# Linear-attention encoder with a gated network: the order of work in the head, where the second tile of tokens comes in

## The chip, the cores and the metric

The kernel runs on all 8 cores of one Trainium2 chip, one batch of 1024 tokens on each, with no exchange between the cores. The time is the device time of the slowest core in microseconds, as the median of several runs. The profile is one execution, taken on the slowest of its cores.

## The reference

The reference normalizes each token of 128 features, sends it through four encoder layers with linear attention, adds the result back, and then runs a gated network with two hidden layers. Cut to the part that is worked on here (the start of layer 0):

```python
x = L0_attn_x_in                                # (8, 1024, 128)
h = _layernorm(x)                               # norm of the input, no scale
x = math.sqrt(d) * h + _sinusoidal_pos_emb(t, d)
for i in range(4):                              # encoder layer
    h = _layernorm(x, ln1_s[i], ln1_b[i])
    q, k, v = h @ Wq + bq, h @ Wk + bk, h @ Wv + bv
    qp, kp = elu(q) + 1, elu(k) + 1             # 16 heads of 8
    kv, ksum = einsum(kp, v), sum(kp)           # over all 1024 tokens
    x = x + (qp @ kv / (qp @ ksum)) @ Wo + bo
    x = x + relu(_layernorm(x, ln2_s[i], ln2_b[i]) @ W1 + b1) @ W2 + b2
```

## The kernel before

The 1024 tokens are worked on as 2 tiles of 512, or 4 segments of 256 (segments 0 and 1 are tile 0, segments 2 and 3 are tile 1). The activations `xc` lie with features on partitions and tokens along the row. Each engine runs an order of instructions written out by hand; semaphores are the only link between engines, so an instruction waits for its releasers and everything behind it in its engine's order waits too.

The head brings a segment `s` in as follows.

- `dve_stats0`, `dve_aggregate0` (VectorE) take mean and variance of each token; `act_rs0` (ScalarE) makes the row scale by a logarithm (L423) and an exponential (L425); `dve_norm0` (VectorE, L241, two instructions) writes the normalized tokens.
- `pe_transpose0` (TensorE, L557) transposes them into the PSUM bank `EMBED[s]`, and `dve_embed` (VectorE, L248) adds the position embedding into `xc`.
- `act_square` (ScalarE, L454), `pe_var` (TensorE, L593, the variance sum over the features), `act_ln_var` (L460) and `act_rstd` (L465) make the layer norm's scale in a bank `VAR`.
- `dve_hi` (L324) multiplies and rounds to the high part, `dve_full` (L334) writes the full product, and `lo` subtracts the two to the low part (on GpSimd at L341 for segments 0 to 2, on VectorE for segment 3). Products on TensorE are sums of three: high by high weights, high by low weights, low by high weights.
- `pe_kv_hi` (L607, L608) and `pe_kv_lo` (L616) make keys and values of a segment, `pe_q_hi` (L632, L633) and `pe_q_lo` (L639) the queries of a tile, and `pe_kvsum` (L649) the sums over all tokens.

Weights are folded with the layer norm's scale and shift: `folds` (ScalarE for layer 0, GpSimd for layer 1) writes the small fold matrices, `pe_fold` (L581) multiplies and `dve_fold_add` (VectorE, L301) adds the biases. `pe_fold(0, 1)` uses bank 5, and that is also the bank of the queries of tile 1 (`Q[1]`), so `pe_q_hi(0, 1)` waits for `dve_fold_add(0, 1)`; the fold itself waits until segment 3's embedding add has read bank 5. `pe_warm_up` (L551) are products of ones into a bank that nobody reads. `pool_mean` (L804) negates the token means for use near the end of the kernel. ScalarE takes the keys and values out of PSUM (`act_key` L471, `act_value` L477), and VectorE finishes the keys (`dve_kp`, L351) and queries (`dve_qp`).

On TensorE the order before is: variance sums of segments 0 and 1, warm-ups, transposes 2 and 3, `kv_hi` 0, variance sum 2, `kv_hi` 1, `kv_lo` 0, variance sum 3, `kv_lo` 1, the queries of tile 0, the second fold, and then tile 1's products. On VectorE the norms of segments 2 and 3 come ahead of the high part of segment 0. All loads are issued by SP at the start and are not touched.

Of the kernel before, what the change touches and what calls it, by code (L numbers as in the profile page):

```python
# [69 lines left out]
def encoder_ffn(nc, x, consts, embed, wpack, vecs, brow, fpack, out):  # L70
    with ExitStack() as ctx:
# [1090 lines left out]
        with nc.Block() as block:  # L1162
# [47 lines left out]
            @block.gpsimd  # L1210
            def _(pool):
                pool.memset(ones[:, :], 1.0).then_inc(ones_set, 1)
                pool_eye()
                pool.memset(v[:, :, D:D + 2], 1.0).then_inc(v_set, 1)
                pool.memset(half_neg[:, :], -0.5)
                pool.memset(eps[:, :], EPS_LN)
                pool_final_shift()
                plus(pool, 0)
                pool_qkv_lo(0)
                folds(pool, 1)  # L1220
                pool_mean()
                for l in range(L):
                    new = f_slots(l - 1) if l > 0 else ()
                    lo(pool, 2 * l, 0)
                    lo(pool, 2 * l, 1)
                    lo(pool, 2 * l, 2)
                    pool_centre(l)
                    if l == 0:
                        pool_w1_lo(0)
                    pool_w2_lo(l)  # L1230
                    pool_f_lo(new[2:])
                    pool_square(2 * l + 1, 2)
                    pool_square(2 * l + 1, 3)
                    lo(pool, 2 * l + 1, 0)
                    lo(pool, 2 * l + 1, 1)
                    lo(pool, 2 * l + 1, 2)
                    lo(pool, 2 * l + 1, 3)
                    if l < L - 1:
                        pool_qkv_lo(l + 1)
                        if l < L - 2:  # L1240
                            folds(pool, l + 2)
                            plus(pool, l + 2)
                        pool_w1_lo(l + 1)
                        pool_f_lo(f_slots(l)[:2])
                pool_square(S, 2)
                pool_rf(2)
                pool_rf(3)
                pool_ru(2)
                gate_lo(pool, 0, 0)
                gate_lo(pool, 0, 1)  # L1250
                pool_ru(3)
                pool_rx(2)
                pool_rx(3)
                gate_lo(pool, 1, 1)
                pool_ry(0)

            @block.scalar
            def _(act):
# [8 lines left out]
                act_ln_var(0, 0)  # L1267
                for l in range(L):
                    act_rstd(2 * l, 0)
                    if l == 0:  # L1270
                        act_rs0(2)
                        act_rs0(3)
                    act_ln_var(2 * l, 1)
                    act_rstd(2 * l, 1)
                    if l == 0:
                        act_square(0, 2)
                    act_ln_var(2 * l, 2)
                    act_square(2 * l, 3)
                    act_rstd(2 * l, 2)
                    act_ln_var(2 * l, 3)  # L1280
                    act_key(l, 0)
                    act_rstd(2 * l, 3)
                    act_value(l, 0)
                    act_key(l, 1)
                    act_value(l, 1)
                    act_q(l, 0)
                    act_key(l, 2)
                    act_value(l, 2)
                    if l == 0:
                        act_w1_hi(0)  # L1290
                    act_key(l, 3)
                    act_value(l, 3)
                    act_q(l, 1)
                    if l == 0:
                        act_constants()
                    act_w2_hi(l)
                    if l > 0:
                        act_f_hi(f_slots(l - 1)[2:])
                    act_ln_den(l, 0)
                    act_rz(l, 0)  # L1300
                    act_ln_den(l, 1)
                    act_ln_den(l, 2)
                    act_rz(l, 1)
                    act_ln_den(l, 3)
                    act_rz(l, 2)
                    act_rz(l, 3)
                    n = 2 * l + 1
                    act_square(n, 0)
                    act_square(n, 1)
                    act_ln_var(n, 0)  # L1310
                    act_rstd(n, 0)
                    act_ln_var(n, 1)
                    act_rstd(n, 1)
                    act_ln_var(n, 2)
                    act_rstd(n, 2)
                    act_ln_var(n, 3)
                    act_rstd(n, 3)
                    if l < L - 1:
                        act_qkv_hi(l + 1)
                    act_relu(l, 0)  # L1320
                    act_relu(l, 1)
                    if l < L - 1:
                        act_w1_hi(l + 1)
                        act_f_hi(f_slots(l)[:2])
                        act_square(n + 1, 0)
                        act_square(n + 1, 1)
                        act_ln_var(n + 1, 0)
                        act_square(n + 1, 2)
# [49 lines left out]
            def _(dve):  # L1378
# [14 lines left out]
                dve_stats0(3)  # L1393
                dve_aggregate0(2)
                dve_aggregate0(3)
                dve_norm0(2)
                dve_norm0(3)
                for l in range(L):
                    new = f_slots(l - 1) if l >= 1 else ()
                    old = f_slots(l - 2) if l >= 2 else ()  # L1400
                    if l > 0:
                        dve_add_ffn(l - 1, 2)
                        dve_row_sums(l)
                        dve_hi(2 * l, 0)
                        dve_full(2 * l, 0)
                        dve_hi(2 * l, 1)
                        dve_add_ffn(l - 1, 3)
                        dve_full(2 * l, 1)
                        dve_low_max(old[2:3])
                    else:  # L1410
                        dve_hi(0, 0)
                        dve_full(0, 0)
                        dve_embed(2)
                        dve_embed(3)
                        dve_hi(0, 1)
                        dve_full(0, 1)
                    dve_hi(2 * l, 2)
                    dve_full(2 * l, 2)
                    dve_low_max(old[3:])
# [103 lines left out]
            def _(pe):  # L1523
# [8 lines left out]
                pe_var(0, 0)  # L1532
                pe_var(0, 1)
                pe_warm_up(6, HEAD_WARM)
                pe_transpose0(2)
                pe_transpose0(3)
                for l in range(L):
                    if l == 0:
                        pe_kv_hi(0, 0)
                    pe_var(2 * l, 2)  # L1540
                    if l > 0:
                        pe_kv_hi(l, 0)
                    pe_kv_hi(l, 1)
                    pe_kv_lo(l, 0)
                    pe_var(2 * l, 3)
                    pe_kv_lo(l, 1)
                    if l == 0:
                        pe_q_hi(0, 0)
                        pe_q_lo(0, 0)
                        pe_fold(0, 1)  # L1550
                    pe_kv_hi(l, 2)
                    if l > 0:
                        pe_q_hi(l, 0)
# [108 lines left out]
```

## Time and profile before

| | |
|---|---|
| median of 3 runs | 181.2 us (181.16 to 181.77) |
| span of the profiled execution, slowest core | 179.6 us |
| spans of the 8 cores | 178.4 to 179.6 us |
| TensorE busy | 168.3 us (94%) |
| VectorE busy | 138.1 us (77%) |
| ScalarE busy | 128.9 us (72%) |
| GpSimd busy | 79.7 us (44%) |

The span runs from the first to the last instruction of the core; the time of a run lies a little above it. A share of busy time is a mean over stages that are limited by different engines.

### The profile page before, as it was taken

What the parts mean: (1) busy time and instruction counts of PE and PEld (TensorE: products, weight loads), DVE (VectorE), ACT (ScalarE), POOL (GpSimd) and SP (SyncE); (2) the same over time, 40 slices, a digit from 0 to 9 for tenths busy, and PEclk for the clock granted to TensorE, in tenths of its full rate; (3) what the DMA queues carried; (4) which work ended last, traced back from release to release, by engine and by line L of the source; (5) the groups of instructions that cost most, each with busy time, mean ns of one, the idle gap of its engine ahead of it and who ended that gap; (6) DMA issues with size and microseconds to landing.
All of it is one profiled execution on the core that took longest, in us unless ns stands there. A gap on an engine that the chain in (4) does not pass through costs nothing.

```text
span 179.6 us, 3155 instructions; the slowest of 8 cores (178.4 to 179.6 us)
## 1 busy us (share of the span) xinstructions
PE 168.3 (94%) x986; PEld 143.7 (80%) x986; DVE 138.1 (77%) x348; ACT 128.9 (72%) x326; POOL 79.7 (44%) x110
## 2 busy tenths in 40 slices
PE   7698999999999999999999999999699799999990
PEld 7587878989787989887989875999678488888890
DVE  6675978787888798988898978898699474665374
ACT  2365867787797786887786877657883299999663
POOL 2364084776674777674727653501167220000030
PEclk9999999999999999999999999999999999999999
DMA  5899805000006000000000000000000000000002
GB/s 97 254 287 327 302 0 177 1 4 0 2 0 175 5 0 0 0 5 0 0 0 4 0 0 0 2 4 0 5 0 0 0 0 4 0 0 0 0 25 97
DMA packets 2905, 7.98 MB, mean 44 GB/s; under 512 B 452, under 2 KB 1220, under 8 KB 2760
## 3 DMA queue, kind: packets, MB, share of 16 engines
q1 hardware_dynamic: 2744, 7.75, 14.3%
q8 instruction: 9, 0.15, 0.3%
q14 instruction: 8, 0.07, 0.1%
q10 hardware_dynamic: 144, 0.02, 0.1%
HBM read 7.25 MB, written 0.52 MB: 43 GB/s over the span
## 4 chain that ended last, share of the span: by engine, by line
PE 77%; DVE 8%; ACT 7%; DMA 3%; issue 2%; POOL 1%; DVEq 0%; ACTq 0%; POOLq 0%
PE bank L910 9%; PE bank L915 9%; PE bank L593 8%; PE bank L699 4%; PE bank L649 4%; PE bank L700 4%; PE bank L708 4%; PE bank L677 4%; PE bank L622 4%; PE bank L624 4%; PE bank L623 4%; PE bank L581 4%; PE bank L658 3%; DMA vec<-vecs 3%; PE bank L616 2%
## 5 line engine op out<-in xcount | busy, mean ns | idle before, releaser
L341 POOL TENSOR_TENSOR hlo<-hf,hhi 127x256 fp32r<-127x256 f32 x28 | 20.5, 740 | 12.2 <-DVE hf L334 11.2
L460 ACT ACTIVATE bank<-bank 128x256 f32<-128x256 f32 x32 | 11.7, 365 | 12.5 <-PE bank L593 12.1
L529 POOL TENSOR_TENSOR wlo<-wall,whi 128x512 fp32r<-128x512 f32 (+1 forms) x12 | 14.3, 1196 | 13.6 <-ACT whi L439 13.6
L393 DVE SCALAR_TENSOR_TENSOR alo<-bank,ahi 128x512 fp32r<-128x512 f32 x32 | 19.7, 680 | 0.1
L324 DVE TENSOR_TENSOR hhi<-xc,bank 127x256 fp32r<-127x256 f32 x32 | 13.4, 418 | 7.7 <-ACT bank L465 7.4
L593 PE MATMUL bank<-sq,ones 128*128 128x256 f32 x64 | 18.8, 396 | 0.5 <-ACT sq L454 0.4
L502 ACT ACTIVATE ahi<-bank 128x512 fp32r<-128x512 f32 x32 | 16.5, 605 | 3.6 <-PE bank L708 3.6
L699 PE MATMUL bank<-hhi,whi 128*128 128x256 f32 x64 | 17.2, 304 | 0.1
L622 PE MATMUL bank<-ahi,whi 128*128 128x256 f32 (+1 forms) x52 | 16.6, 318 | 0.0
L624 PE MATMUL bank<-alo,whi 128*128 128x256 f32 (+1 forms) x52 | 15.9, 306 | 0.0
L623 PE MATMUL bank<-ahi,wlo 128*128 128x256 f32 (+1 forms) x52 | 15.9, 306 | 0.0
L700 PE MATMUL bank<-hhi,wlo 128*128 128x256 f32 x64 | 15.7, 282 | 0.0
L454 ACT ACTIVATE sq<-xc 128x256 f32<-128x256 f32 x27 | 10.9, 414 | 6.6 <-DVE xc L399 2.9
L516 POOL TENSOR_TENSOR sq<-xc 128x256 f32<-128x256 f32 x9 | 5.5, 612 | 21.0 <-DVE xc L399 9.1
L915 PE MATMUL bank<-alo,fhi 128*128 128x512 f32 (+1 forms) x44 | 14.2, 374 | 0.1
L910 PE MATMUL bank<-ahi,fhi 128*128 128x512 f32 (+1 forms) x44 | 14.2, 374 | 0.0
L545 POOL TENSOR_TENSOR flo<-fw,fhi 128x512 fp32r<-128x512 f32 x11 | 13.9, 1280 | 0.0
L593 PEld LDWEIGHTS bank<-sq,ones 128*128 128x128 f32 x64 | 10.3, 189 | 3.7 <-ACT sq L454 2.4
L699 PEld LDWEIGHTS bank<-hhi,whi 128*128 128x128 f32 x64 | 12.1, 188 | 1.4 <-DVE hf L334 0.8
L910 PE MATMUL bank<-ghi,fhi 128*128 128x512 f32 (+1 forms) x36 | 12.8, 370 | 0.0
L915 PE MATMUL bank<-glo,fhi 128*128 128x512 f32 (+1 forms) x36 | 12.7, 367 | 0.0
L465 ACT ACTIVATE bank<-bank 128x256 f32<-128x256 f32 x32 | 11.9, 373 | 0.7
(165 smaller groups left out, 500.2 us busy)
## 6 DMA issues: line engine op xcount, KB each, us to landing
fw<-fpack SPq DMA_DIRECT2D x1, 2816.0 KB, 16.2
wall<-wpack SPq DMA_DIRECT2D x3, 448.0 KB, 3.9
wall<-wpack SPq DMA_DIRECT2D x4, 320.0 KB, 6.6
xt<-x SPq DMA_DIRECT2D x2, 256.0 KB, 5.4
emb<-embed SPq DMA_DIRECT2D x2, 256.0 KB, 5.5
out<-ob SPq DMA_DIRECT2D x4, 128.0 KB, 1.9
wall<-wpack SPq DMA_DIRECT2D x1, 256.0 KB, 8.1
wall<-wpack SPq DMA_DIRECT2D x1, 192.0 KB, 5.5
```

Of the source, the lines that this page charges most:

```text
L341: engine.tensor_tensor(feats(hlo)[:, seg(s)], product, feats(hhi)[:, seg(s)], ALU.subtract).then_inc(lo_done[s], 1)
L393: dve.scalar_tensor_tensor(alo[:, m, tile(t)], bank(4 * t + m), 0.0, ahi[:, m, tile(t)], ALU.max, ALU.subtract).then_inc(rlo_done, 1)
L502: act.activation(ahi[:, m, tile(t)], bank(4 * t + m), ACT.Relu).then_inc(rhi_done, 1)
L529: pool.tensor_tensor(wlo[:, l % 2, cols], wall[:, l % 2, cols], whi[:, l % 2, cols], ALU.subtract).then_inc(done, 1)
L593: pe.matmul(rstd(j, s), ones[:, :], sq[:, seg(s)], start=True, stop=True).then_inc(var_done, 1)
L622: pe.matmul(out_ap, lhi, rhi, start=start, stop=False)
L623: pe.matmul(out_ap, llo, rhi, start=False, stop=False)
L624: return pe.matmul(out_ap, lhi, rlo, start=False, stop=stop)
L699: pe.matmul(o, whi[:, l % 2, w1_cols(m)], hhi[:, seg(s)], start=s % SPT == 0, stop=False)
L700: pe.matmul(o, wlo[:, l % 2, w1_cols(m)], hhi[:, seg(s)], start=False, stop=False)
L910: pe.matmul(out_ap, fhi[:, w], xh, start=start, stop=False)
L915: return pe.matmul(out_ap, fhi[:, w], xl, start=False, stop=stop)
```

## The change

The same instructions run in another order on four engines, in the head alone.

- VectorE: the high part and full product of segment 0 come ahead of the norm of segment 2, those of segment 1 between the norms of segments 2 and 3; the embedding adds of segments 2 and 3 follow after both.
- ScalarE: the logarithm of segment 1's variance comes ahead of the row scale of segment 2, and the row scale of segment 3 behind segment 1's exponential.
- TensorE: keys and values of segments 0 and 1 and the queries of tile 0 come between and behind the transposes of segments 2 and 3, and ahead of the variance sum of segment 2; the second fold comes between the variance sums of segments 2 and 3.
- GpSimd: the mean comes behind the low part of segment 1, and layer 1's fold matrices behind the low part of segment 2.

```diff
--- before.py
+++ after.py
@@ -1217,13 +1217,15 @@
                 pool_final_shift()
                 plus(pool, 0)
                 pool_qkv_lo(0)
-                folds(pool, 1)
-                pool_mean()
                 for l in range(L):
                     new = f_slots(l - 1) if l > 0 else ()
                     lo(pool, 2 * l, 0)
                     lo(pool, 2 * l, 1)
+                    if l == 0:
+                        pool_mean()
                     lo(pool, 2 * l, 2)
+                    if l == 0:
+                        folds(pool, 1)
                     pool_centre(l)
                     if l == 0:
                         pool_w1_lo(0)
@@ -1267,12 +1269,12 @@
                 act_ln_var(0, 0)
                 for l in range(L):
                     act_rstd(2 * l, 0)
+                    act_ln_var(2 * l, 1)
                     if l == 0:
                         act_rs0(2)
-                        act_rs0(3)
-                    act_ln_var(2 * l, 1)
                     act_rstd(2 * l, 1)
                     if l == 0:
+                        act_rs0(3)
                         act_square(0, 2)
                     act_ln_var(2 * l, 2)
                     act_square(2 * l, 3)
@@ -1393,8 +1395,6 @@
                 dve_stats0(3)
                 dve_aggregate0(2)
                 dve_aggregate0(3)
-                dve_norm0(2)
-                dve_norm0(3)
                 for l in range(L):
                     new = f_slots(l - 1) if l >= 1 else ()
                     old = f_slots(l - 2) if l >= 2 else ()
@@ -1410,10 +1410,12 @@
                     else:
                         dve_hi(0, 0)
                         dve_full(0, 0)
+                        dve_norm0(2)
+                        dve_hi(0, 1)
+                        dve_full(0, 1)
+                        dve_norm0(3)
                         dve_embed(2)
                         dve_embed(3)
-                        dve_hi(0, 1)
-                        dve_full(0, 1)
                     dve_hi(2 * l, 2)
                     dve_full(2 * l, 2)
                     dve_low_max(old[3:])
@@ -1532,22 +1534,25 @@
                 pe_var(0, 0)
                 pe_var(0, 1)
                 pe_warm_up(6, HEAD_WARM)
+                pe_kv_hi(0, 0)
                 pe_transpose0(2)
+                pe_kv_hi(0, 1)
+                pe_kv_lo(0, 0)
                 pe_transpose0(3)
+                pe_q_hi(0, 0)
+                pe_kv_lo(0, 1)
+                pe_q_lo(0, 0)
+                pe_var(0, 2)
+                pe_fold(0, 1)
+                pe_var(0, 3)
                 for l in range(L):
-                    if l == 0:
-                        pe_kv_hi(0, 0)
-                    pe_var(2 * l, 2)
                     if l > 0:
+                        pe_var(2 * l, 2)
                         pe_kv_hi(l, 0)
-                    pe_kv_hi(l, 1)
-                    pe_kv_lo(l, 0)
-                    pe_var(2 * l, 3)
-                    pe_kv_lo(l, 1)
-                    if l == 0:
-                        pe_q_hi(0, 0)
-                        pe_q_lo(0, 0)
-                        pe_fold(0, 1)
+                        pe_kv_hi(l, 1)
+                        pe_kv_lo(l, 0)
+                        pe_var(2 * l, 3)
+                        pe_kv_lo(l, 1)
                     pe_kv_hi(l, 2)
                     if l > 0:
                         pe_q_hi(l, 0)
```

## Rows read from the trace of the kernel before

**Rows 1.** The profile's page: the span, busy times, and the chain by engine.

```profile
span 179.6 us, 3155 instructions; the slowest of 8 cores (178.4 to 179.6 us)
...
PE 168.3 (94%) x986; PEld 143.7 (80%) x986; DVE 138.1 (77%) x348; ACT 128.9 (72%) x326; POOL 79.7 (44%) x110
...
PE 77%; DVE 8%; ACT 7%; DMA 3%; issue 2%; POOL 1%; DVEq 0%; ACTq 0%; POOLq 0%
```

**Rows 2.** Busy us and counts of PE, PEld, DVE, ACT, POOL; PEclk, DMA, GB/s.

```profile
12.00:24.00 12.00, 11.32 (x73) 9.54 (x72) 9.52 (x26) 7.48 (x25) 4.76 (x9) 1.00 0.83 281
```

**Rows 3.** The chain of waits from 10.2 to 24 us: start us, us, what.

```profile
16.19 0.70 PE bank L593 x2
16.89 0.23 PE bank L616 x2
17.13 0.23 PE bank L632
...
17.82 0.86 PE bank L581 x4
18.68 0.12 PE bank L607
...
19.93 0.47 PE bank L632
...
21.44 2.13 PE bank L649 x16
```

**Rows 4.** The chain of waits from 30 to 32.5 us.

```profile
31.80 0.43 PE bank L593 x2
```

**Rows 5.** VectorE's timeline: start us, us, what, count, idle before and releaser.

```profile
12.10 1.11 DVE L241 TENSOR_SCALAR qp<-xt,mv,rs 128x128 f32<-128x128 f32 x4 [1.07 <-ACT rs L425]
13.13 0.41 DVE L324 TENSOR_TENSOR hhi<-xc,bank 127x256 fp32r<-127x256 f32 x1
...
13.80 0.75 DVE L248 TENSOR_TENSOR xc<-bank,emb 128x256 f32<-128x256 f32 x2
14.46 0.41 DVE L324 TENSOR_TENSOR hhi<-xc,bank 127x256 fp32r<-127x256 f32 x1
...
16.45 0.42 DVE L324 TENSOR_TENSOR hhi<-xc,bank 127x256 fp32r<-127x256 f32 x1 [1.25 <-ACT bank L465]
...
17.90 0.42 DVE L324 TENSOR_TENSOR hhi<-xc,bank 127x256 fp32r<-127x256 f32 x1 [0.70 <-ACT bank L465]
...
19.11 0.68 DVE L301 TENSOR_TENSOR wall<-bank,br 128x512 f32<-128x512 f32 x1
```

**Rows 6.** ScalarE's timeline from 11 to 18 us.

```profile
11.36 0.37 ACT L465 ACTIVATE bank<-bank 128x256 f32<-128x256 f32 x1
11.63 0.20 ACT L423 ACTIVATE rs<-mv 128x2 f32<-128x2 f32 x1
...
14.24 0.42 ACT L454 ACTIVATE sq<-xc 128x256 f32<-128x256 f32 x1 [1.18 <-DVE xc L248]
15.45 0.37 ACT L460 ACTIVATE bank<-bank 128x256 f32<-128x256 f32 x1 [0.79 <-PE bank L593]
15.73 0.41 ACT L454 ACTIVATE sq<-xc 128x256 f32<-128x256 f32 x1
...
16.93 0.37 ACT L460 ACTIVATE bank<-bank 128x256 f32<-128x256 f32 x1 [0.51 <-PE bank L593]
...
17.47 0.40 ACT L465 ACTIVATE bank<-bank 128x256 f32<-128x256 f32 x1
```

**Rows 7.** TensorE's timeline from 11 to 15 us.

```profile
11.19 1.50 PE L551 MATMUL bank<-ones 128*128 128x128 f32 x12
12.76 0.95 PE L557 MATMUL bank<-eye,qp 128*128 128x128 f32 x4
...
14.71 0.70 PE L593 MATMUL bank<-sq,ones 128*128 128x256 f32 x2 [0.38 <-ACT sq L454]
```

**Rows 8.** GpSimd's timeline at 14 us.

```profile
14.03 0.73 POOL L341 TENSOR_TENSOR hlo<-hf,hhi 127x256 fp32r<-127x256 f32 x1 [1.24 <-DVE hf L334]
```

## The prediction

> **What bounds the kernel now.** I read the page first. TensorE is busy for 94% of a span of 179.6 us and fills 77% of the chain that ended last [rows 1]; the median of the runs, 181.2 us, is 1.6 us above that span, and I carry those 1.6 us over unchanged. Read alone, the page says that TensorE is the bound and that closing its gaps pays. The change lies between 11 and 24 us, so I asked for that stretch. From 12 to 24 us TensorE is busy 11.32 of 12 us at a granted clock of 1.00, that is the 2.4 GHz level [rows 2]; little is left to close.
>
> The chain of waits shows what times it. It runs through TensorE in order from the variance sum of segment 3 (16.19 us) through segment 0's query products and the fold to the q products of tile 1 at 19.93 us and the key-value sums at 21.44 us [rows 3]. The other engines' timelines show a second chain beside it, as late as the first: the embedding add of segment 2 on VectorE (13.80) releases its square on ScalarE (14.24), the variance sum, the logarithm (15.45), the square of segment 3 (15.73, behind that logarithm in ScalarE's order), the variance sum at 16.19, its logarithm (16.93), the exponential (17.47), and on VectorE the high part of segment 3 (17.90) [rows 3, 5, 6]. From 17.90 VectorE runs its written order almost without a gap: full product, low part, fold add (19.11 to 19.79), and on to the keys [rows 5]. The q products of tile 1 wait for that fold add, because the queries' bank Q[1] is the fold's bank 5. They start 0.14 us after it, with a restart (0.47 us for the first, where the next ones take 0.23) [rows 3, 5]. So whatever moves segment 3's high part moves everything from 19.93 us on. That high part hangs on the embedding add of segment 2 and on when the two variance sums get TensorE.
>
> **The change, part by part.** No instruction is added or removed; no DMA is moved, so SP's queue keeps its order. Four orders change.
>
> *VectorE.* Before, the norms of segments 2 and 3 (four instructions) wait until 12.10 us for the row scale, behind one exponential on ScalarE [rows 5, 6]. Now the high part of segment 0 comes first. It needs the exponential that starts at 11.36 and takes 0.37 us, and a wait of this kind ends 0.03 us after its releaser (exponential 17.47 + 0.40, high part at 17.90): it starts at 11.76, or 0.34 us before today's first norm [rows 5, 6]. High part and full product take 0.67 us together (13.13 to 13.80), the four norms 1.03 (12.10 to 13.13), so two norms 0.515 [rows 5]. The new order gives: high and full 0 at 11.76, norm 2 at 12.43, high and full 1 at 12.945, norm 3 at 13.61, embedding add 2 at 14.13. Against 13.80 that is 0.33 us later: 0.34 gained at the start, 0.67 lost, as segment 1's pair now stands ahead of the add.
>
> *ScalarE.* Segment 1's logarithm now comes ahead of the row scale of segment 2. The scale's first step would start at 11.90 instead of 11.63 (a logarithm takes 0.28 us of the queue, 15.45 to 15.73), and today's norm starts 0.47 us after that step: 12.37, just before VectorE gets to it at 12.43 [rows 5, 6]. Cost nothing, with 0.06 us of cover. Segment 3's scale and segment 1's exponential are wanted later than they come.
>
> *TensorE.* The warm-ups end at 12.69, and the products of segment 0 go ahead of transpose 2 [rows 7]. Transposes 2 and 3 end at 13.71 today, 0.50 us after the last norm ends (13.21) [rows 5, 7]. Norm 3 will end at 13.61 + 0.595 = 14.205, so transpose 3 ends at 14.71. Segment 1's products now queue behind transpose 2's wait for its norm, which ends at 13.03. What stands ahead of transpose 3 (eight products of 0.12, one transpose pair, a low pair of 0.24) is done by about 14.4 [rows 3]. Behind it now stand q high (two of 0.23), the low pair of segment 1 (0.24) and q low (0.23): to 15.65. Only then comes the variance sum of segment 2. Its input is ready earlier: the square starts 0.44 us after the add, at 14.57, and the sum could start 0.47 us after that, at 15.04, and end, with the restart of 0.70, at 15.74 [rows 3, 5, 6]. In the stream it needs 0.43 [rows 4], so it ends at 16.08. Today its logarithm starts at 15.45, so the sum ends at 15.41 [rows 6]. Loss here 0.67: 0.33 from VectorE and 0.34 from TensorE's order. ScalarE's later square, logarithm and exponential keep their distances.
>
> The fold (0.86 us) now fills TensorE from 16.08 to 16.94 while segment 3's square runs (16.40 to 16.81). Segment 3's variance sum follows, and ends between 17.37 (in the stream) and 17.55 (with the restart), against 16.89 [rows 3, 4, 6]. I take 17.5, since its input comes only 0.1 us ahead of the fold's end, nearer the restart row. Gain 0.07, bounds 0 to 0.19. Its logarithm is then 0.6 us late, and so are the exponential, the high part of segment 3 (18.5), the fold add (19.7) and the q products of tile 1 (20.5).
>
> What TensorE did early does not come back. By 19.93 us it will have less to do, but it sits waiting for the fold add; from there the queue holds the same instructions as today (q, low parts, constants, the 2.13 us of sums). The fold's early end helps nobody, as the add stands behind segment 3's low part on VectorE. The waits that this opens on TensorE (for GpSimd's low part of segment 2 near 18.1 us, for the add near 19.6) lie under the same late add.
>
> *GpSimd.* The folds of layer 1 and the mean go behind the low parts. The low parts of segments 0 and 1 take 0.73 us each [rows 8] and start about 1.4 us earlier, in time for the products above. Layer 1's first fold is wanted after the key-value sums, whose queue ends at 23.57 [rows 3], and GpSimd is through with it by about 20.4 (the low part of segment 2 near 18.0 to 18.7, then four small ones): no cost.
>
> **Sum.** 0.33 + 0.34 - 0.07 = +0.60 us. The bounds of the terms give +0.48 to +0.67. Nothing behind 24 us waits for a fixed time, so the shift reaches the end: span 180.2, time 181.8 us, 0.3% slower. The median is uncertain by some 0.3 us, so the likeliest case's own range is 181.4 to 182.2. About 0.5% (0.9 us, 180.3 to 182.1) is what a measurement of this kernel can tell from no change.
>
> **Rivals.**
> *A: TensorE's gaps are what counts (faster).* The variance sum of segment 2 finds TensorE idle, and restarts cost 0.27 us each (0.70 against 0.43) at the two sums [rows 3, 4]. If the order fills the 0.38 us ahead of the first [rows 7] and both restarts, it gives 0.92: 180.3 us. For it: the chain runs through TensorE. Against it: it needs the high part of segment 3 before 17.90, and my count has it at 18.5; the case is decided there. 7%.
> The Trainium skill (Perfetto Trace Analysis, Optimization Strategy) would point this way: it says to find the gaps on the most contended engine and let what they wait for start sooner. By that rule the gain would be bounded by the 0.68 us of idle in [rows 2], or 180.5.
> *B: only VectorE's term counts.* The products of tile 0 turn out earlier, or the variance sum gets in by 15.04, and the loss is 0.33 or less: 181.2 to 181.5. For it: 0.1 us here and there in TensorE's restarts. Against it: transpose 3 can't go before norm 3. 17%.
> *C: the change doesn't do what it says*: the second tile's chain has slack and all stays within 0.1 us, 181.2. Against it: every idle stretch of VectorE from 16.45 to 17.90 ends on ScalarE [rows 5], none on TensorE. 6%.
> *D: GpSimd and VectorE get in each other's way.* The norms of segments 2 and 3 now run beside the low parts of segments 0 and 1, where today they run beside the folds. If each norm pair waited out one low part, 0.73 us once or twice: 182.5 to 183.3. Against it: segment 1's high part, at 14.46 beside the low part of 14.03, takes 0.41 us, as the ones alone do [rows 5, 8]. 8%, a drop of TensorE's clock in its longer waits included, which 1.00 through the present ones speaks against [rows 2].
> The Trainium skill (GPSIMD Engine Reference, Key points) speaks for D: it says that GpSimd shares its SBUF interfaces with VectorE, with contention where VectorE works in a two-port mode or reads two inputs there. By that rule the norms, with one SBUF tensor each, are the ones to watch; no row here has one beside a low part.
>
> **Numbers.** Forecast 62%, A 7%, B 17%, C 6%, D 8%. The time is 181.8. Cutting A and D off leaves out 15%; 181.0 to 182.4 holds the forecast, B and C with the spread of the runs. Faster by over 0.5% is A and the lower tail: 7%. Slower by over 0.5% is D and the upper fifth of the forecast's case: 18%. The rest, 75%, is within.
>
> **What would show it.** All counted from the start of segment 0's exponential (11.36 today). Right: embedding add 2 after 2.77 us (2.44 today); the variance sum of segment 2 right behind q low, not behind its square; segment 3's logarithm after 6.2 (5.57 today) and its high part after 7.1 (6.54 today); TensorE idle just ahead of the tile 1 q products, with the fold add as releaser. Wrong: that high part after less than 6.7 us, norms longer than 0.35 us each, or a low part of segment 2 that the fold add waits for.

## The result: slower by 1.2%, and the profile after

The kernel after the change takes 184.0 us in the median of five runs (four of 183.3 to 184.5, one of 200.4) against 181.2 (181.16 to 181.77). Ratios, and the times of the experiments, leave out runs like the last, where the cores of one die ran at a lower clock, and runs over 1.5% above the fastest of their kernel. The ratio is 1.0116, interval 1.0065 to 1.0166: +2.1 us, with +1.2 to +3.0. The forecast was +0.6 and its range ended at 182.4 us. The profiled execution took 183.4 us.

The page of the kernel after, against [rows 1]: span, TensorE's busy time, and the chain by engine.

```profile
span 181.7 us, 3155 instructions; the slowest of 8 cores (179.8 to 181.7 us)
...
PE 170.4 (94%) x986; PEld 145.8 (80%) x986; DVE 139.0 (77%) x348; ACT 129.1 (71%) x326; POOL 79.5 (44%) x110
...
PE 79%; DVE 9%; ACT 7%; issue 2%; POOL 1%; DVEq 0%; POOLq 0%; ACTq 0%
```

TensorE is still "94% busy" and fills more of the chain than before; its busy time grew by 2.1 us with not one product more. The page can't say why. The two slowest cores are also shifted against each other: core 0 after begins segment 0's exponential at 10.42 us, core 5 before at 11.36. So I count everything from that exponential's start, as the prediction did. VectorE's timeline of core 0 after, against [rows 5] (start us, us, what, count, idle before and releaser):

```profile
10.89 0.42 DVE L324 TENSOR_TENSOR hhi<-xc,bank 127x256 fp32r<-127x256 f32 x1 [0.72 <-ACT bank L465]
...
11.56 1.04 DVE L241 TENSOR_SCALAR qp<-xt,mv,rs 128x128 f32<-128x128 f32 x2
12.52 0.41 DVE L324 TENSOR_TENSOR hhi<-xc,bank 127x256 fp32r<-127x256 f32 x1
...
13.18 1.04 DVE L241 TENSOR_SCALAR qp<-xt,mv,rs 128x128 f32<-128x128 f32 x2
14.14 0.41 DVE L248 TENSOR_TENSOR xc<-bank,emb 128x256 f32<-128x256 f32 x1
...
18.57 0.42 DVE L324 TENSOR_TENSOR hhi<-xc,bank 127x256 fp32r<-127x256 f32 x1 [0.70 <-ACT bank L465]
...
19.78 0.68 DVE L301 TENSOR_TENSOR wall<-bank,br 128x512 f32<-128x512 f32 x1
...
25.64 0.29 DVE L365 TENSOR_TENSOR kbc<-cst,bank 128x128 f32<-128x128 f32 x1 [1.69 <-PE bank L649]
```

GpSimd's timeline of the same core, against [rows 8]:

```profile
11.78 0.73 POOL L341 TENSOR_TENSOR hlo<-hf,hhi 127x256 fp32r<-127x256 f32 x1 [2.19 <-DVE hf L334]
13.40 0.73 POOL L341 TENSOR_TENSOR hlo<-hf,hhi 127x256 fp32r<-127x256 f32 x1 [0.89 <-DVE hf L334]
```

And ScalarE's, against [rows 6]:

```profile
10.42 0.37 ACT L465 ACTIVATE bank<-bank 128x256 f32<-128x256 f32 x1
...
16.12 0.37 ACT L460 ACTIVATE bank<-bank 128x256 f32<-128x256 f32 x1 [1.12 <-PE bank L593]
...
17.60 0.37 ACT L460 ACTIVATE bank<-bank 128x256 f32<-128x256 f32 x1 [0.51 <-PE bank L593]
```

Embedding add 2 starts 14.14 - 10.42 = 3.72 us after the exponential (before 2.44, forecast 2.77). The order is the forecast one and VectorE never idles in it, but a pair of norms now lasts 1.04 us instead of some 0.60. The group of the four norms, in core 5 before and in core 0 after, shows that two of them are to blame (ns: shortest, median, longest):

```profile
L241 DVE TENSOR_SCALAR qp<-xt,mv,rs x4: 339/340/345, 12.1 to 12.9; 128x128 f32<-128x128 f32 x4
...
L241 DVE TENSOR_SCALAR qp<-xt,mv,rs x4: 334/561/782, 11.6 to 13.4; 128x128 f32<-128x128 f32 x4
```

In each pair the first norm takes its 0.34 us and the second 0.78. The GpSimd rows show what lies beside: a low part starts at 11.78, 0.22 us after the pair, and ends at 12.51; the pair ends at 12.60. At the second pair it is 13.40 + 0.73 = 14.13 and 13.18 + 1.04 = 14.22. Both times the late norm ends 0.09 us after the low part.

Behind the add, segment 2's logarithm starts at +5.70 (before 4.09), segment 3's at +7.18 (before 5.57, forecast 6.2), and segment 3's high part at +8.15 (before 6.54, forecast 7.1). The distance between the two logarithms is 1.48 us before and after. TensorE's timeline of core 0 after, against [rows 3, 7]:

```profile
12.65 0.44 PE L557 MATMUL bank<-eye,qp 128*128 128x128 f32 x2 [0.43 <-DVE qp L241]
...
14.28 0.44 PE L557 MATMUL bank<-eye,qp 128*128 128x128 f32 x2 [0.32 <-DVE qp L241]
...
14.79 0.40 PE L633 MATMUL bank<-hhi,wlo 128*128 128x512 f32 x1
...
15.26 0.40 PE L639 MATMUL bank<-hlo,whi 128*128 128x512 f32 x1
15.49 0.59 PE L593 MATMUL bank<-sq,ones 128*128 128x256 f32 x2
...
16.86 0.70 PE L593 MATMUL bank<-sq,ones 128*128 128x256 f32 x2
...
18.80 0.51 PE L616 MATMUL bank<-whi,hlo 128*128 128x256 f32 x2 [0.47 <-POOL hlo L341]
...
20.60 0.55 PE L632 MATMUL bank<-hhi,whi 128*128 128x512 f32 x1 [0.81 <-DVE wall L301]
20.95 0.63 PE L633 MATMUL bank<-hhi,wlo 128*128 128x512 f32 x1
...
22.93 2.67 PE L649 MATMUL bank<-v,kp 128*128 128x130 f32 x16
```

The order is again the forecast one: the variance sum of segment 2 stands right behind the queries' low product, and TensorE waits ahead of tile 1's q products with the fold add as releaser. Its waits between 12 and 21 us are 0.43, 0.32, 0.47 and 0.81 us. Behind the last of them the q product at L633 takes 0.63 us, where the same product of tile 0 took 0.40 at 14.79. The sums take 2.67 us. The windows of this stretch, against [rows 2], show it as a granted clock (busy us and counts of PE, PEld, DVE, ACT, POOL; PEclk, DMA, GB/s):

```profile
18.00:20.00 2.00, 1.32 (x9) 0.91 (x8) 1.33 (x4) 2.00 (x8) 1.98 (x4) 1.00 0.95 346
20.00:22.00 2.00, 1.40 (x5) 1.25 (x6) 2.00 (x6) 1.05 (x3) 0.21 (x2) 0.71 0.71 261
22.00:24.00 2.00, 2.00 (x10) 1.90 (x10) 1.96 (x4) 1.43 (x5) 1.12 (x2) 0.50 0.06 27
24.00:26.00 2.00, 2.00 (x17) 1.98 (x17) 0.36 (x2) 0.63 (x1) 2.00 (x3) 0.93 0.00 0
```

From about 20.9 to 24.3 us the clock is 0.50, the 1.2 GHz level. Core 7 shows the same; the six others stay at 1.00. VectorE's first product with the mask, which follows the sums, is at 25.64 in core 0 (above). The same row of core 5 before, whose exponential starts at 11.36, and of core 2 after, where it starts at 10.04:

```profile
23.61 0.29 DVE L365 TENSOR_TENSOR kbc<-cst,bank 128x128 f32<-128x128 f32 x1 [0.33 <-PE bank L649]
...
23.91 0.29 DVE L365 TENSOR_TENSOR kbc<-cst,bank 128x128 f32<-128x128 f32 x1 [0.33 <-PE bank L649]
```

That is +13.87 us in core 2 and on all six cores that keep 1.00, +15.22 in core 0 (+15.21 in core 7), +12.25 before on all eight. So the change costs 1.62 us on every core, and 1.35 more where the clock falls. The two add up to the slowest cores' spans: 179.6 (core 5 before) - 0.94 (the earlier exponential) + 2.97 = 181.6, and core 0 has 181.7. The timed runs agree: each lists the span and the mean clock of every core, and the cores with a mean clock of at least 0.992 have a median span of 178.7 before (in the runs beside the first experiments) and 180.3 after, the same 1.6 us.

### The profile page after: what moved, and what is told of

Its sections match the earlier page's. It is cut to its first block, busy times and chain, and to the rows that moved or that the text cites. A ratio compares the mean times of both kernels' runs of the same rounds, so it can differ in the third digit from the quotient of the medians.

```text
span 181.7 us, 3155 instructions; the slowest of 8 cores (179.8 to 181.7 us)
## 1 busy us (share of the span) xinstructions
PE 170.4 (94%) x986; PEld 145.8 (80%) x986; DVE 139.0 (77%) x348; ACT 129.1 (71%) x326; POOL 79.5 (44%) x110
## 4 chain that ended last, share of the span: by engine, by line
PE 79%; DVE 9%; ACT 7%; issue 2%; POOL 1%; DVEq 0%; POOLq 0%; ACTq 0%
PE bank L910 9%; PE bank L915 9%; PE bank L593 7%; PE bank L649 4%; PE bank L699 4%; PE bank L700 4%; PE bank L708 4%; PE bank L677 4%; PE bank L581 4%; PE bank L622 4%; PE bank L551 4%; PE bank L624 4%; PE bank L623 4%; PE bank L658 3%; PE bank L616 2%
## 5 line engine op out<-in xcount | busy, mean ns | idle before, releaser
L465 ACT ACTIVATE bank<-bank 128x256 f32<-128x256 f32 x32 | 11.9, 373 | 0.6
```

## The experiments

Two causes were in question: GpSimd holding VectorE's norm, against the rival that norms are slow where they now stand, behind products that write PSUM; and, for the late cores, TensorE's waits, against a clock that falls anyway. In each run "the add" is embedding add 2, "the mask" the first mask product, both counted from segment 0's exponential.

**Low parts behind the norms.** GpSimd's low part of segment 0 waits until the norm beside it is written, segment 1's likewise. Against the kernel after:

```diff
+                    if l == 0:
+                        pool.wait_ge(xn0_done, 3)
                     lo(pool, 2 * l, 0)
+                    if l == 0:
+                        pool.wait_ge(xn0_done, 4)
                     lo(pool, 2 * l, 1)
```

> The changed kernel, with GpSimd's low parts of segments 0 and 1 waiting until the norms of segments 2 and 3 are written, so that no two-input subtraction runs beside a norm. Times are counted from the start of segment 0's exponential on ScalarE. In the changed kernel the second instruction of each norm lasts 0.78 us instead of 0.34 and the embedding add of segment 2 starts after 3.72 us. Theory H (a two-input subtraction on GpSimd holds VectorE's next norm until it has ended): all norms 0.34 us, the embedding add after 2.77 to 2.85 us, the first mask product of the attention after 12.9 us on cores with full clock (13.87 in the changed kernel, 12.25 before). Rival N (the norms are slow because of the products that stand ahead of them on VectorE): norms stay at 0.78, the add at 3.7. The waits of TensorE ahead of the q products of tile 1 stay about as long, so the clock may still fall on some cores; time 182.0 to 183.2 by H, 183.5 to 184.5 by N.

The group of its norms on core 5:

```profile
L241 DVE TENSOR_SCALAR qp<-xt,mv,rs x4: 339/340/343, 11.7 to 13.2; 128x128 f32<-128x128 f32 x4
```

VectorE's timeline there, with an exponential that starts at 10.60:

```profile
13.43 0.42 DVE L248 TENSOR_TENSOR xc<-bank,emb 128x256 f32<-128x256 f32 x1
...
23.75 0.29 DVE L365 TENSOR_TENSOR kbc<-cst,bank 128x128 f32<-128x128 f32 x1 [0.33 <-PE bank L649]
```

All four norms are back at 0.34 us, at their new place. The add comes after 2.83 us on all eight cores, the mask after 13.15 on seven; on core 6 the clock fell to 0.50 and it is 14.51. Two of its runs took 182.3 and 182.7 us, too few for a ratio. The add is 0.89 us earlier than after the change, the mask only 0.72: the delayed low part of segment 1 keeps TensorE's low product waiting, and from the add to segment 2's logarithm it is 2.16 us here and 1.98 after the change.

**The waits filled.** Two warm-up products ahead of the low product of segment 2 and four ahead of tile 1's q products, of ones into the sums' bank ahead of its use; nothing reads them. Against the kernel after:

```diff
+                    if l == 0:
+                        pe_warm_up(2, KVSUM)
                     pe_kv_lo(l, 2)
                     pe_kv_hi(l, 3)
+                    if l == 0:
+                        pe_warm_up(4, KVSUM)
                     pe_q_hi(l, 1)
```

> The changed kernel, with six warm-up products of ones more on TensorE: two ahead of the low part of segment 2's keys and four ahead of the q products of tile 1, where TensorE now waits 0.47 and 0.81 us; they go into a bank that is free there. Theory C (TensorE's clock falls to 1.2 GHz on some cores because these waits leave it idle): the granted clock stays at 1.00 on all eight cores from 18 to 26 us, and the first mask product comes 13.9 us after segment 0's exponential on all eight (in the changed kernel 13.87 on six, 15.2 on two); time 0.5 to 1.2 us below the changed kernel, 182.5 to 183.3. Rival K (the fall has another cause than these waits, such as the load of all cores): the clock still falls on some cores and the time stays at 183.3 to 184.5, or rises by the products' 0.1 to 0.3 us.

The add is still at 3.72 and the mask at 13.87, but now on all eight cores, with a clock of 1.00 through the head. The window of core 3 in which core 0 of the kernel after had 0.71:

```profile
20.00:22.00 2.00, 2.00 (x15) 1.79 (x15) 2.00 (x5) 1.52 (x4) 0.00 (x0) 1.00 0.50 196
```

The ratio over 12 runs is 1.0071 [1.0038, 1.0103]. It stands below 1.0116, but the intervals overlap: the trace shows the clock held in one execution, and the runs don't show a gain. Nor do they show fewer falls: 41 of the 96 core records have a mean clock under 0.992, against 26 of 120 of the kernel before on that chip. These means cover the whole kernel, and in which stretch the clock fell wasn't recorded.

**Both together.**

```diff
+                        pool.wait_ge(xn0_done, 3)
...
+                        pool.wait_ge(xn0_done, 4)
...
+                        pe_warm_up(2, KVSUM)
...
+                        pe_warm_up(4, KVSUM)
```

> The changed kernel with both cures: GpSimd's low parts of segments 0 and 1 wait for the norms, and TensorE's two waits at tile 1's products are filled with six warm-up products. If hold and clock are the two things my sum lacked, what is left is the orders' own cost: the first mask product 13.15 to 13.25 us behind segment 0's exponential on all eight cores (12.25 before, 13.87 or 15.2 in the changed kernel), no clock below 1.00 from 14 to 26 us, and a time 0.9 to 1.3 us above the kernel before (ratio 1.004 to 1.007). Rival: a third cause is still in the loss, and the time stays at the ratio of 1.01 or more.

The add at 2.83, the mask at 13.15 on all eight cores, clock 1.00 in the head: the norms are no longer held, and no core fell. The ratio is 1.0073 [1.0051, 1.0095] over 10 runs. It can't be told from the one above, though the mask is 0.7 us (0.4%) earlier: both intervals are about as wide as that.

**The old order of TensorE alone.** VectorE, ScalarE and GpSimd as after the change:

```diff
-                pe_kv_hi(0, 0)
                 pe_transpose0(2)
-                pe_kv_hi(0, 1)
-                pe_kv_lo(0, 0)
                 pe_transpose0(3)
...
                 for l in range(L):
+                    if l == 0:
+                        pe_kv_hi(0, 0)
+                    pe_var(2 * l, 2)
```

> The changed kernel's orders on VectorE, ScalarE and GpSimd with TensorE's order of before: the variance sum of segment 2 behind segment 0's high products, queries of tile 0 and the fold behind the second variance sum. By my terms TensorE's order cost 0.34 us and the rest lies on VectorE: the embedding add stays 3.7 us behind segment 0's exponential, the first mask product comes after 13.5 us (13.87 in the changed kernel, 12.25 before). Theory C: TensorE keeps its work close to the q products of tile 1 and has no long wait there, so the clock stays at 1.00 on all cores and the time is 182.4 to 183.0. Rival K: the clock falls on some cores all the same, 183.3 or more. A rival for the terms: if TensorE's order alone made the loss, the mask product is back at 12.3 to 12.6 and the time at 181.2 to 181.6.

The mask product on core 0, whose exponential starts at 10.09:

```profile
23.60 0.29 DVE L365 TENSOR_TENSOR kbc<-cst,bank 128x128 f32<-128x128 f32 x1 [0.33 <-PE bank L649]
```

The add at 3.70 and the mask at 13.51 on all eight cores: TensorE's order is worth 13.87 - 13.51 = 0.36 us. But the time is 184.1 us, 1.0121 [1.0061, 1.0181], where I had expected 182.4 to 183.0 and no fall of the clock. The profiled execution shows none; the waits have moved ahead of the transposes, as TensorE's rows on core 0 show, with the largest wait longer than after the change:

```profile
12.31 0.44 PE L557 MATMUL bank<-eye,qp 128*128 128x128 f32 x2 [0.89 <-DVE qp L241]
13.92 0.44 PE L557 MATMUL bank<-eye,qp 128*128 128x128 f32 x2 [1.17 <-DVE qp L241]
```

In the timed runs 8 of 40 core records have a mean clock under 0.984, and none of 120 of the kernel before on that chip. In which stretch those fell wasn't recorded; that the longer waits did it is not shown.

**The hold, made in the order of before.** Two subtractions of the low parts' shape on GpSimd beside the norms, writing into a buffer not yet in use, with folds and mean moved behind the low parts. Against the kernel before:

```diff
-                folds(pool, 1)
-                pool_mean()
+                pool.wait_ge(emb_in[0], 16)
+                pool.wait_ge(rs0_done, 3)
+                for n in range(2):
+                    pool.tensor_tensor(feats(alo)[:, KB - 1, seg(n)], feats(emb)[:, seg(0)], feats(emb)[:, seg(1)], ALU.subtract)
```

> The kernel before, with two extra two-input subtractions of 127 x 256 on GpSimd that start with the norms of segments 2 and 3 (they write a buffer that is not yet in use); GpSimd's mean and folds of layer 1 go behind the low parts, as in the changed kernel. VectorE's order is that of before: the four norms follow each other with no product ahead of them. Theory H: at least one of these norms lasts 0.6 us or more and the embedding add comes 0.5 to 1.2 us later than before (2.44 us behind segment 0's exponential), that is after 2.9 to 3.7 us. Rival N: norms 0.34 us, the add after 2.44.

The group of norms on core 0:

```profile
L241 DVE TENSOR_SCALAR qp<-xt,mv,rs x4: 335/548/764, 10.8 to 12.4; 128x128 f32<-128x128 f32 x4
```

VectorE's timeline at the norms:

```profile
10.76 1.95 DVE L241 TENSOR_SCALAR qp<-xt,mv,rs 128x128 f32<-128x128 f32 x4 [0.99 <-ACT rs L425]
```

And GpSimd's, with the two subtractions:

```profile
10.87 1.51 POOL L1223 TENSOR_TENSOR alo<-emb 127x256 fp32r<-127x256 f32 x2 [1.32 <-ACT rs L425]
```

The norms stand where they always stood, ahead of the first products, and two of four take 0.75 and 0.76 us. The add comes after 3.28, 0.84 later. With the first run this settles it: the neighbour holds the norm, not its place. The one run took 182.65 us; cores 2 and 3 dropped to 0.50 from about 14.6 us, behind TensorE waits of 0.48, 0.50 and 0.38 us.

**The kernel before, with a wait.** Its six warm-ups ahead of the transposes left out:

```diff
                 pe_var(0, 1)
-                pe_warm_up(6, HEAD_WARM)
                 pe_transpose0(2)
```

> The kernel before without the six warm-up products between the variance sums of tile 0 and the transposes of segments 2 and 3. They write a bank that nobody reads, and TensorE waits for the norms there in any case, so no other order changes. Theory C (waits of TensorE in the head let its clock fall on some cores): the granted clock falls to 0.50 on some of the eight cores between 12 and 20 us, these cores' mask product comes more than 0.5 us later than 12.25 us behind segment 0's exponential, the others' stays at 12.25; time 0.3 to 1.5 us above the kernel before. Rival K (waits are not what lowers it): 1.00 and 12.25 on all cores, time as before.

TensorE's timeline of core 5:

```profile
11.51 0.95 PE L557 MATMUL bank<-eye,qp 128*128 128x128 f32 x4 [1.41 <-DVE qp L241]
...
13.46 1.22 PE L593 MATMUL bank<-sq,ones 128*128 128x256 f32 x2 [0.38 <-ACT sq L454]
```

Its windows behind the wait (columns as above):

```profile
12.00:14.00 2.00, 1.60 (x7) 1.23 (x8) 1.95 (x6) 0.42 (x1) 0.73 (x1) 0.84 1.21 314
14.00:16.00 2.00, 2.00 (x9) 1.86 (x8) 0.28 (x1) 0.97 (x3) 0.73 (x1) 0.50 1.00 365
16.00:18.00 2.00, 2.00 (x9) 1.66 (x9) 0.65 (x3) 1.15 (x5) 0.73 (x1) 0.80 0.91 304
```

All eight cores wait 1.41 us there and lose nothing in the chain (the add stays at 2.44). Five keep 1.00 and reach the mask at 12.25 as before; three fall to 0.50 and are late by 0.64, 1.19 and 1.18 us. So a wait that the chain covers isn't free: the clock can fall behind it on any core, and the slowest of eight sets the time. Two of its runs took 182.3 and 183.2 us, too few for a ratio.

The kernel before has such a place of its own, far behind the head. Near 126 us TensorE waits for VectorE's normalized tokens, 1.07 to 1.12 us on every core, and on cores 1, 2 and 3 the clock falls behind that; core 1 (columns of the second row as above):

```profile
126.05 0.41 PE L894 MATMUL bank<-eye,xn 128*128 128x128 f32 x2 [1.12 <-DVE xn L878]
...
128.00:130.00 2.00, 2.00 (x8) 1.81 (x8) 1.80 (x9) 1.34 (x2) 0.80 (x3) 0.50 0.00 0
```

From the mask to the end these three cores take 156.9 to 157.2 us, the five others 155.9 to 156.4. So a lower mean clock of a core in the timed runs doesn't yet tell of a fall in the head.

**The variance sums early.** The first experiment, with TensorE's variance sums ahead of the queries and the fold last:

```diff
                 pe_transpose0(3)
+                pe_var(0, 2)
                 pe_q_hi(0, 0)
                 pe_kv_lo(0, 1)
                 pe_q_lo(0, 0)
-                pe_var(0, 2)
-                pe_fold(0, 1)
                 pe_var(0, 3)
+                pe_fold(0, 1)
```

> The changed kernel with GpSimd's low parts waiting for the norms, and on TensorE the variance sum of segment 2 directly behind transpose 3 and that of segment 3 ahead of the fold. It measures the term that I gave to TensorE's order: the sum of segment 2 waits for its square and ends about 4.45 us behind segment 0's exponential instead of 4.95, the mask product comes after 12.55 to 12.7 us instead of 13.15. Rival: TensorE's order costs nothing, and the mask product stays at 13.15.

The add stays at 2.83; segment 2's logarithm comes at 4.48 instead of 4.99, the mask at 12.65 instead of 13.15. Of these 0.50 us 0.15 to 0.18 is the low product's wait (2.16 - 1.98 by the logarithms), and the rest, some 0.35, the sums' place behind the queries. What is left over 12.25 is VectorE's order: 0.40. One of its runs took 181.7 us. TensorE's wait ahead of tile 1's q products is still 0.81 to 0.83 us here, unfilled, and the clock stays at 1.00 on all eight cores.

**Only what costs nothing.** The kernel before with segment 0's products first, both norms together behind them, and low parts that wait for the norms:

```diff
-                dve_norm0(2)
-                dve_norm0(3)
...
                         dve_full(0, 0)
+                        dve_norm0(2)
+                        dve_norm0(3)
                         dve_embed(2)
...
+                    if l == 0:
+                        pool.wait_ge(xn0_done, 4)
                     lo(pool, 2 * l, 0)
...
+                pe_kv_hi(0, 0)
                 pe_transpose0(2)
```

> A new version of the kernel before: on VectorE segment 0's high part and full product go into the wait ahead of the norms, then both norms and both embedding adds, and segment 1's pair behind them; TensorE runs segment 0's high products ahead of transpose 2; GpSimd's low part of segment 0 waits until both norms are written. By my terms the embedding add of segment 2 comes 2.16 to 2.25 us behind segment 0's exponential (2.44 before), all norms 0.34 us, the mask product after 11.9 to 12.05 us (12.25 before). Time 0.2 to 0.4 us below the kernel before, which the runs may not tell from no change. Rival: the second variance sum or GpSimd's later low part takes the gain back, and the mask product stays at 12.25 or later.

The add at 2.33 and the mask at 12.16, 0.1 us ahead of the kernel before, norms 0.34, clock 1.00 in the head. I had expected the add at 2.16 to 2.25 and the mask at 11.9 to 12.05. The ratio is 1.0023 [0.9988, 1.0058]: no difference.

**And the fold earlier.** The same with the fold right behind the second variance sum, its add ahead of segment 3's low part, and two warm-ups behind the transposes:

```diff
                     dve_full(2 * l, 3)
-                    lo(dve, 2 * l, 3)
                     if l == 0:
                         dve_fold_add(0, 1)
+                    lo(dve, 2 * l, 3)
...
                     pe_var(2 * l, 3)
+                    if l == 0:
+                        pe_fold(0, 1)
```

> A version meant to be faster than both kernels: the one with both norms ahead of segment 1's pair, and on TensorE the fold right behind the variance sum of segment 3, on VectorE its add ahead of segment 3's low part, and two warm-up products in TensorE's wait ahead of the first of these sums. By the chain that I hold decisive (segment 3's high part, the fold add, the q products of tile 1) the mask product comes 11.85 to 11.95 us behind segment 0's exponential (12.25 before, 12.16 in the version without these), all cores at full clock in the head, and the time is 0.3 to 0.4 us below the kernel before, within what the runs can tell. Rival: keys and values on ScalarE or the keys' finish on VectorE set the sums' start, and it stays at 12.1 to 12.2.

VectorE's mask product on core 0, whose exponential starts at 10.06:

```profile
22.03 0.29 DVE L365 TENSOR_TENSOR kbc<-cst,bank 128x128 f32<-128x128 f32 x1 [0.33 <-PE bank L649]
```

The mask is at +11.96 to +11.97 on all eight cores, 0.29 us ahead of the kernel before. The ratio is 0.9985 [0.9944, 1.0025] over 12 runs: a gain of that size is within what these runs can tell from nothing. No version here is shown to beat the kernel before.

**One input instead of two.** The subtractions of the held kernel above, replaced by a scaling of one tensor:

```diff
-                    pool.tensor_tensor(feats(alo)[:, KB - 1, seg(n)], feats(emb)[:, seg(0)], feats(emb)[:, seg(1)], ALU.subtract)
+                    pool.tensor_scalar(feats(alo)[:, KB - 1, seg(n)], feats(emb)[:, seg(0)], 2.0, None, ALU.mult)
```

> The kernel before with two one-input multiplications of 127 x 256 on GpSimd beside the norms, in the place of the two-input subtractions of the earlier run (which held two norms to 0.76 us and the embedding add to 3.28 us). If only an operation with two inputs holds a norm: all norms 0.34 us and the add 2.44 us behind segment 0's exponential, as before. If any GpSimd operation does: norms of 0.6 us or more, the add after 3.0 us or later.

The norms and GpSimd's operations on core 0:

```profile
L241 DVE TENSOR_SCALAR qp<-xt,mv,rs x4: 345/386/544, 11.3 to 12.2; 128x128 f32<-128x128 f32 x4
...
L1223 POOL TENSOR_SCALAR alo<-emb x2: 872/902/933, 11.4 to 12.4; 127x256 fp32r<-127x256 f32 x2
```

The add comes after 2.53, only 0.09 late, though GpSimd is busy longer beside the norms (0.90 us an operation). That lies between the two outcomes named ahead: the norms are lengthened, but to 0.54 us at most. How long that operation takes with VectorE quiet isn't shown. The one run took 183.3 us, set by core 6, whose exponential started at 12.45 us (9.96 to 11.01 on the others) and whose clock fell at 130 us, far behind the head.

## Why the prediction was wrong, step by step

**The step that failed by most: "two norms 0.515".** It priced the pair from norms that ran beside GpSimd's folds and mean. Beside a low part a pair occupies VectorE for 0.96 us (11.56 to 12.52), 0.45 more, twice: 0.9 of the 1.62 us. This is rival D's mechanism, given 8%, at 0.45 a pair instead of 0.73, because the low part starts 0.22 us behind the pair, and the pair would have lasted some 0.60 us anyway. My evidence against D was a high part that took 0.41 us beside a low part [rows 5, 8]. It is an instruction of another kind: of its two inputs one is in SBUF and the other, the scale, in a PSUM bank. The norm's input and output are both in SBUF. After the change the same pair of facts stands side by side: the high part at 12.52, 0.41 us, and the norm at 0.78. The Trainium skill (SBUF — State Buffer, Who interferes with whom) says that tensor_scalar, the norm's kind, can work in a mode that uses both of VectorE's ports, that the port pair shared with GpSimd goes to whichever instruction starts first, and that the other blocks for the whole of it, while an instruction with at most one SBUF input outside those modes doesn't contend. By that rule the second norm, if it runs in that mode, had to wait out the low part; the trace agrees, with its end 0.09 us behind the low part's end in both pairs. The one-input operation did less than that rule says: the longest norm took 0.54 us beside 0.90 us of it. Which ports the instructions used no run here shows; that the neighbour holds the norm is shown.

**"The waits that this opens on TensorE ... lie under the same late add": wrong on two cores of eight.** In the chain they do, and six cores paid nothing for them. On cores 0 and 7 the granted clock fell behind them, at a cost of 1.35 us. I had "a drop of TensorE's clock in its longer waits" within rival D and spoke against it with 1.00 through the present waits; but the longest of those is filled with warm-ups, and without them 3 cores of 8 fell. With the waits filled all eight kept 1.00. One profile proves little here, as the run with the early sums kept 1.00 too; but over all twelve profiles the clock fell in the head on 8 of 56 cores in the seven kernels whose longest TensorE wait there is 0.5 to 1.4 us, and on none of 40 in the five where it is 0.44 us or less. That the waits let it fall rests on these counts. The Trainium skill (TensorE: Matmul & The Clock Gate, Part 1: The HAM clock gate) says that the throttled clock is the default and activity releases it, with the moment varying from run to run. The trace agrees in that the clock of core 0 came back, at 24.3 us, behind a stretch with TensorE busy 2.00 of 2.00 us (22 to 24 us). What varied most is which cores fell: two after the change, one in the first experiment, two beside the added subtractions and three without the warm-ups, of eight that run the same program. Why these and not the others stays open.

**VectorE's order: +0.33 forecast, 0.39 to 0.40 measured.** The embedding add without the hold stands at 2.83 against 2.44. The rest of the miss is the start: the high part came 0.47 us after the exponential began (10.42 to 10.89), not 0.40.

**TensorE's order: +0.34 forecast, 0.33 to 0.36 measured**, by the distance from the add to segment 2's logarithm (1.65 us before, 1.98 after) and by the run with TensorE's old order.

**The fold that fills TensorE: -0.07 forecast, 0.00 measured.** The distance of the two logarithms stayed at 1.48 us; the end of segment 3's variance sum that I put at 17.5 should have been 17.55, the restart row's end of my bounds.

**What held.** Segment 3's high part does time the fold add and tile 1's q products, so the head's delay reached the end: 1.62 us at the mask, 1.6 us in the spans. ScalarE's new order and the folds moved behind the low parts cost nothing to be seen. On a core that keeps 1.00 the terms are 0.39 + 0.36 + 0.89 (3.72 - 2.83) = 1.64, against the 1.62 measured.

**The rivals.** A is out: segment 3's high part came at 8.15 after the exponential, and it had to be under 6.54. The rule of the Trainium skill (Perfetto Trace Analysis, Optimization Strategy) named with it, to find the gaps on the most contended engine and let what they wait for start sooner, isn't put to the test: the change opened waits of 0.43, 0.32, 0.47 and 0.81 us on TensorE, where 0.68 us were idle from 12 to 24 us before [rows 2]. The chain across VectorE and ScalarE decided. B and C are out, as both VectorE's and TensorE's terms are there.

## What to carry to other kernels

Evidence that two engines don't disturb each other holds only for the kinds of operands it was read from: before a VectorE instruction with all operands in SBUF is moved beside a GpSimd operation, look for a row of just that pair, or price it at the end of the GpSimd operation. A wait of TensorE that the chain covers still has a price when the clock falls behind it, and with eight cores the slowest sets the time, so such waits are worth filling with products that nobody reads; here that went with a full clock in the profiles, and a gain in the time is not shown. Gains of up to 0.3 us in the head of this kernel show in the trace and not in the runs.

## What the runs showed of the hardware that I had not expected

- A two-input subtraction on GpSimd (127x256, 0.73 us) lengthens a VectorE norm (128x128, SBUF to SBUF) from 0.34 to 0.78 us and keeps its own 0.73 there; of the two added subtractions the first, which starts 0.11 us behind a norm, took 0.82 us and the second 0.72. A product with one input in PSUM keeps its 0.41 us beside it.
- Several short TensorE waits (0.43, 0.32, 0.47, 0.81 us) were followed by the 1.2 GHz level on some cores and not on others with the same waits: on two of eight after the change. Behind one wait of 1.41 us it was three of eight, one of them ahead of any further wait.
- At 1.2 GHz the head loses 0.64 to 1.36 us of time a fall, in the stretches seen here; the fall near 128 us goes with some 1 us more from the mask to the end.
